# Moving VectorE's LayerNorm statistics from between two output stages to between two query stages

## The edit

The two calls for pair j+2 move up in VectorE's list: from behind `o_columns(j, 0)` to between `q_low(j + 1, 0)` and `q_low(j + 1, 1)`. No instruction is added, left out or altered, and no other engine's list changes. They run in the bodies with `ahead`, which are 14 of the 16.

```diff
                 if prep:
                     k_low(j + 1)
                     q_low(j + 1, 0)
+                if ahead:
+                    ln_stats(j + 2)
+                    ln_moments(j + 2)
                 if prep:
                     q_low(j + 1, 1)
                 o_tokens(j, 0)
                 o_columns(j, 0)
-                if ahead:
-                    ln_stats(j + 2)
-                    ln_moments(j + 2)
                 o_tokens(j, 1)
                 o_columns(j, 1)
```

## The program it belongs to

```
xq, cx = layer_norm(x), layer_norm(context)       # x [32,256,256], context [32,77,256]
q, k, v = xq @ q_w, split(cx @ kv_w)              # 16 heads of 16
attn = softmax(where(mask, -max, q k^T * 0.25))
x = x + (attn v) @ proj_w + proj_b
return x + gelu(layer_norm(x) @ fc1_w + fc1_b) @ fc2_w + fc2_b
```

## Baseline

| | |
|---|---|
| median of 3 runs | 805.91 us (804.95 to 808.24) |
| span of the profiled execution | 804.3 us |
| TensorE matmul busy | 759.1 us, 94% |
| VectorE busy | 618.3 us, 77% |
| ScalarE busy | 562.3 us, 70% |
| GpSimd busy | 180.2 us, 22% |
| load of x (`xa`), issue to landing | 4.0 us, x16 |

### Its profile

How to read it: one execution, slowest core, us unless ns; L and a number is a source line. 1 busy time by engine, 2 the same in 40 slices (tenths; PEclk the granted TensorE clock), 3 DMA queues, 4 the chain that set the end, 5 groups by cost and what they waited for, 6 DMA issues and landing times.

```text
span 804.3 us, 16998 instructions
## 1 busy us (share of the span) xinstructions
PE 759.1 (94%) x5615; PEld 638.3 (79%) x5615; DVE 618.3 (77%) x1379; ACT 562.3 (70%) x781; POOL 180.2 (22%) x185
## 2 busy tenths in 40 slices
PE   6748899999999999999999999999999999999998
PEld 6635779788787978878787978878797887878687
DVE  5736778798787879878887988888787888877453
ACT  4607776777777677777777778767777777776832
POOL 2311122221202222220322222021222213031230
PEclk9759999999999999999999999999999999999999
DMA  8766649385775939486594939667493956739100
GB/s 239 153 100 154 85 148 151 109 136 125 140 116 148 134 111 144 112 156 109 145 125 141 131 93 164 114 152 110 145 145 110 141 121 135 111 115 142 32 28 26
DMA packets 89478, 100.47 MB, mean 125 GB/s; under 512 B 9060, under 2 KB 63576, under 8 KB 89432
## 3 DMA queue, kind: packets, MB, share of 16 engines
q1 hardware_dynamic: 88694, 99.55, 64.7%
q10 hardware_dynamic: 754, 0.53, 0.3%
HBM read 69.22 MB, written 30.83 MB: 124 GB/s over the span
## 4 chain that ended last, share of the span: by engine, by line
PE 44%; issue 21%; DVE 13%; DMA 10%; ACT 4%; POOL 4%; SPq 2%; ACTq 1%; DVEq 0%; POOLq 0%
PE A L866 15%; PE F L866 10%; DMA QR<-qd 4%; PE F L990 3%; PE F L992 3%; PE F L991 3%; PE ST L918 2%; DMA kd<-k_lo 2%; DVE xT_hi L638 2%; DVE g_lo L594 2%; DMA qd<-q_lo 2%; DVE o_tok L680 2%; DMA xin<-in_x 1%; POOL oT_lo L434 1%; PE A L961 1%
## 5 line engine op out<-in xcount | busy, mean ns | idle before, releaser
L508 ACT ACTIVATE probs<-ST 78x512 f32<-78x512 f32 x256 | 137.5, 588 | 61.7 <-PE ST L936 58.1
L990 PE MATMUL F<-w_hi,g_hi 128*128 128x256 f32 x480 | 138.7, 289 | 0.0
L594 DVE TENSOR_TENSOR g_lo<-g_f,g_hi 128x512 fp32r<-128x512 f32 x128 | 109.3, 854 | 32.9 <-ACT g_hi L542 30.0
L992 PE MATMUL F<-w_hi,g_lo 128*128 128x256 f32 x480 | 134.0, 279 | 0.0
L991 PE MATMUL F<-w_lo,g_hi 128*128 128x256 f32 x480 | 134.0, 279 | 0.0
L528 ACT ACTIVATE QM<-mask_u 77x2048 fp32r<-77x2048 uint8 x64 | 116.8, 1897 | 0.0
L423 POOL TENSOR_TENSOR xin<-xin,projb 128x1024 f32<-128x1024 f32 x16 | 38.2, 2387 | 316.3 <-DMA xin<-in_x 316.3
L936 PE MATMUL ST<-QM,KM 127*78 127x256 f32 x512 | 94.5, 296 | 3.7 <-ACT probs L508 2.0
L990 PEld LDWEIGHTS F<-w_hi,g_hi 128*128 128x128 f32 x480 | 90.4, 188 | 6.2 <-issue 6.2
L434 POOL TENSOR_TENSOR oT_lo<-g_f,oT_hi 128x512 fp32r<-128x512 f32 x32 | 41.2, 1286 | 229.2 <-ACT oT_hi L515 229.2
L991 PEld LDWEIGHTS F<-w_lo,g_hi 128*128 128x128 f32 x480 | 90.6, 189 | 0.0
(11 more groups left out here) (168 smaller groups left out, 1891.0 us busy)
## 6 DMA issues: line engine op xcount, KB each, us to landing
QM<-qd SPq DMA_DIRECT2D x48, 512.0 KB, 14.5
xa<-in_x SPq DMA_DIRECT2D x16, 512.0 KB, 4.0
qd<-q_hi SPq DMA_DIRECT2D x32, 256.0 KB, 2.2
qd<-q_lo SPq DMA_DIRECT2D x32, 256.0 KB, 2.3
xin<-in_x SPq DMA_DIRECT2D x16, 512.0 KB, 5.0
QR<-qd SPq DMA_DIRECT2D x16, 480.0 KB, 5.2
out<-xin SPq DMA_DIRECT2D x30, 256.0 KB, 6.8
KM<-kd SPq DMA_DIRECT2D x48, 156.0 KB, 6.9
```

What stands on the lines that cost most here:

```text
L508: act.activation(probs[:, quad % NSLOT, 2 * (p % 2):2 * (p % 2) + 2], ST[p % 2][0:MX].rearrange("p (h n) -> p h n", n=N), ACT.Exp, scale=S ...
L594: return dve.tensor_tensor(dst, src, hi.bitcast(F32), ALU.subtract)
L990: pe.matmul(dst, g_hi[:, k, tok], w2_hi[:, k], start=(k == 0), stop=False)
L992: last = pe.matmul(dst, g_lo[:, k, tok], w2_hi[:, k], start=False, stop=(k == HC - 1))
```

## On the chip

The kernel now needs 0.87% less time.

The changed kernel took 798.77 us (median of 7 runs, 797.48 to 803.64) against 805.94 us before in the same runs: a ratio of 0.9913, 95% interval 0.989 to 0.9935. That is 7.2 us less, where 4.7 us had been forecast. The forecast time was 801.2 us, from 798.8 to 804.8 us, so the measured one lies at the very end of that range.

What follows compares the result with a forecast made beforehand. TensorE was taken to bound the steady bodies. Of its 6.0 us of waits for batch 1's low part 4.5 to 5 us would go, the QR wait staying: 801.2 us, from 798.8 to 804.8 us.

Steps and rivals of the forecast that it cites:

- The new place is free: Between q's low halves VectorE idles 3.01 us; the 2.49 us block fits with 0.5 us spare, q's second half unmoved.
- How far the output of batch 1 advances: Batch 1's second transpose, and GpSimd's low part behind it, come about 1.65 us sooner, limited by the last attention products.
- the term of 4.5 to 5 us: TensorE's wait for batch 1's low part, 6.0 us in 8 waits, shrinks by 4.5 to 5 us.
- The discount for a wait that something else would end at once: One of TensorE's 8 low-part waits may see no gain, so 4.5 to 5 us of 6.0 is counted.
- The wait for QR stays: The row maxima's wait for QR, 6.3 us in 8, goes through q's second half and the loads and stays.
- The way to a slower time: Short idle stretch or late x delays q's second half and QR: 0.5 us in 14 bodies gives 808 us; slower: 0.04.

## Looking back

### Why the prediction was right, and why it was too small

**The main cause.** In its old place, between the attention outputs of the two batches, the block of statistics held back VectorE's output of batch 1, the second of a body's two batches, and with it GpSimd's low part `oT_lo`, for which TensorE's second output projection waited. In its new place VectorE waits for ScalarE anyway. With a copy of the block put back into the old place, and the real one left in the new, the kernel took 807.0 us: a ratio to the kernel before of 1.0 (0.9985 to 1.0015), so that all of the 7.2 us was gone.

**The new place is free: right.** Forecast was that the block's 2.49 us fit into the idle stretch of 3.01 us between the low parts of the two halves of q. In the traces the second half of q starts 12.35 us into the body, 12.34 us before, with 0.33 us of the stretch left in the body shown. Taking the statistics over 16 columns of 256 only gave no gain (800.7 us), and 21.2 us more of VectorE's waiting for ScalarE.

**How far the output of batch 1 advances: right.** Forecast was 1.65 us and not 2.49, as its second transpose needs the last attention products. The transpose came 1.54 us sooner on average, GpSimd's low part 1.49 us, and VectorE now waits 0.88 us for those products. This is in part why five spare instructions of 1.69 us in all, put into the old place, cost nothing (799.3 us) where 2.49 us cost everything: the transposes wait there anyway, and the low part, 0.61 us later than with the change, is still done before TensorE gets to it.

**What TensorE gets back: too small.** The step that was mis-sized is the term of 4.5 to 5 us for TensorE's wait for the low part, taken from a line of 6.0 us in the list of waits. Read from starts, the wait was 7.4 us; that is why the time came out at the end of the forecast range and not in its middle. Without a wait the second projection starts 1.25 us behind the first product for the row maxima, in 13 bodies of the changed kernel (1 to 13, counted from 0) within 0.1 us of that. Before, it started up to 2.11 us behind, and the excess adds up to 5.9 us in bodies 1 to 13 and 1.5 us in body 0, where the least distance is 0.55 us. One such body before:

```profile
448.91 0.62 PE L918 MATMUL ST<-KR,QR 125*128 125x234 f32 x4
...
449.95 0.28 PE L992 MATMUL F<-w_hi,g_lo 128*128 128x256 f32 x1
451.02 0.38 PE L866 MATMUL A<-pw_hi,oT_hi 128*128 128x256 f32 x1 [0.79 <-POOL oT_lo L434]
```

The list of waits counts from the modelled end of the matmul before and leaves out small gaps: a matmul of 256 columns is drawn with 0.28 us, while the next one starts 0.12 us behind it, so each wait of the list is about 0.16 us short (0.79 us above, where the next start comes 0.95 us late). The Trainium skill says in "Perfetto Trace Analysis", Tensor Engine Instruction, that the end of a matmul is estimated and not observed; the trace agrees, with 0.28 us drawn for 0.12 us from start to start. The discount for a wait that something else would end at once was wrong as well: none took its place there.

Of the 8.6 us between the two profiled spans (804.3 and 795.7 us) the stretch from the first row maxima to the second projection has 7.5 us, the stretch from there to the transposes of h, which follow VectorE's row maxima, 1.0 us, and the time up to body 0 another 0.5 us; the small rest runs the other way. The time from the start of a body to its first maxima adds up to nothing, but of two parts: 0.9 us less in body 0, where TensorE's granted clock from 56 to 60 us was 0.64 before and 1.00 after, and 0.9 us more in the others, where QR came later. The parts of the start are chance. In a second profile of the changed kernel body 0 began 0.9 us later than before the change, and the span was still 797.8 us; the stretch to the second projection gave 7.7 us there, the one to the transposes of h only 0.35 us.

**The wait for QR stays: right, and it now shows in the length of the body.** TensorE's wait for QR, the copy of q that a DMA lays out for the row maxima, was forecast to stay. It was 6.3 us before and 6.5 us after. Before, the second projection began at 23.7 to 24.1 us of bodies 1 to 13 while the first row maxima, which need QR, moved between 21.7 and 22.9 us: the output of batch 1 covered the lateness of QR. Now the projection follows the maxima and begins at 22.9 to 24.7 us. That fits the wider spread of the changed kernel (797.5 to 803.6 us, against 805.0 to 808.2 us before), but that the spread comes from QR was not tried.

**The way to a slower time did not come about.** Feared was that x lands late or the idle stretch is too short in some bodies. VectorE waited for x in no body, and the second half of q still had to wait for ScalarE in each of the 14, by 0.33 to 1.06 us.

**What the prediction did not see.** It followed one path, from batch 1's output to the second projection. VectorE's list behind that output is a second one: residual, moments, row maxima, and then TensorE's transposes of h. With the block moved behind batch 1's output the second projection started 0.82 us sooner than before, but the transposes of h 0.37 us later, TensorE waited 9.3 us for the row maxima, and the kernel took 810.8 us. The change works since it takes the block out from in front of both.

### What to carry to other kernels

Move work of an engine into a stretch where that engine waits for another one, and check what its list does on both sides: moving a block behind the urgent output only hands the delay to whatever follows it. A delay counts only beyond the slack of its deadline (1.69 us per body in the old place were free, 2.49 us cost 7 to 8 us over all bodies). Size a wait of TensorE from start to start against a body that does not wait, not from the list of waits.

### What the runs showed of the hardware

With the block left out of VectorE's bodies, its first instruction behind the loop's branch stood 4.1 to 4.8 us in each of five passes, against 0.16 to 0.21 us with the block in place, and the kernel took 828.6 us: less work, and 20.6 us slower than the kernel before in the same runs. In one such body TensorE then waited, and its granted clock fell. Busy time by stretch in that body (us, then each engine's busy time and instructions, the granted clock, DMA):

```profile
338.00:341.00 3.00, 2.83 (x21) 2.14 (x19) 0.42 (x1) 2.85 (x5) 2.58 (x2) 1.00 0.57 167
341.00:344.00 3.00, 0.00 (x0) 0.00 (x0) 1.45 (x3) 0.66 (x2) 2.10 (x1) 1.00 0.21 69
...
347.00:351.00 4.00, 3.57 (x16) 2.09 (x18) 1.77 (x4) 1.42 (x4) 0.00 (x0) 0.50 0.27 80
351.00:354.00 3.00, 3.00 (x27) 2.05 (x20) 0.76 (x2) 1.46 (x3) 0.00 (x0) 0.92 0.52 183
```

TensorE did nothing from 341 to 344 us, and from 347 to 351 us its clock was at half (1.2 GHz). The body took 52.2 us, against 45.7 us with the change: a stop of 4.1 us on VectorE cost more than its own length. The DMA queues tell what ran in these stops. A queue of instructions carried more (packets, MB, share), first with the block left out, then with the change:

```profile
q14 instruction: 38, 0.31, 0.1%
```

```profile
q14 instruction: 13, 0.11, 0.1%
```

Two of its packets, of 8 KB each, start within each of the five stops (at 339.4 and 339.7 us in the body above), while in the changed kernel this queue is empty from 229 to 704 us. The Trainium skill, "Runtime: NRT & Kernel Launch", Instruction fetch mechanics, says that a taken branch whose target is not among the instructions at hand forces a fetch before the engine goes on. The trace agrees, with two packets of instructions in each stop and none in the passes of the changed kernel. That VectorE waited for just these packets, and why the shorter list brings them, is not shown.

VectorE's subtraction of two tiles in SBUF (`g_lo`, 128x512) takes 0.69 us. In the changed kernel it took 1.66 to 2.80 us in the 14 bodies where it meets GpSimd's addition to `xin` of 2.4 us, and ended 0.55 us behind that addition in each of them, as it did in the kernel before (1.86 to 2.70 us). The low part of k, its store and so the chain to QR stand behind it. Here is one of them, after the change:

```profile
380.32 2.39 POOL L428 TENSOR_TENSOR xin<-xin,fc2b 128x1024 f32<-128x1024 f32 x1
380.46 2.80 DVE L594 TENSOR_TENSOR g_lo<-g_f,g_hi 128x512 fp32r<-128x512 f32 x1
383.18 0.65 DVE L645 SCALAR_TENSOR_TENSOR k_lo<-A,bias,k_hi 128x154 fp32r<-128x154 f32 x2
```
